# Routing records scattered all behind the last attention step

## The diff under test

The table that names how many scatters are issued up to which unit of the last step is emptied. `place_records(RECORDS_AT[n])` is then called in no unit, and the call behind the loop issues all 64.

```diff
@@ -490,7 +490,7 @@
 
 BLOCKS = D // 32
 LINKS, LINKS_1 = 21, 14
-RECORDS_AT = {15: 3, 16: 6, 17: 9, 18: 11, 19: 13}
+RECORDS_AT = {}
 NEWTON = 11
 RSQRT_SEED = 0x5F3759DF
 EXPONENTIALS_AT = {14: 0, 17: 1}
```

## What the kernel has to compute

```python
mod = (_silu(L0_c) @ L0_wmod).reshape(L0_c.shape[0], 6, 1, -1)
...
h = _layernorm(x, axis=-1) * (1 + ca) + sa
x = x + ga * _L0_attn_ref(h, L0_attn_Wqkv_w, L0_attn_Wqkv_b)
h = _layernorm(x, axis=-1) * (1 + cb) + sb
x = x + gb * _L0_ffn_ref(h, L0_ffn_gate_w, L0_ffn_Wg, ...)

def _routing(x2d, gate_w):
    logits = x2d @ gate_w.T
    rw = jax.nn.softmax(logits.astype(jnp.float32), axis=-1)
    scores = jax.nn.sigmoid(logits.astype(jnp.float32))
    _, sel = jax.lax.top_k(scores, TOP_K)
    w = jnp.take_along_axis(rw, sel, axis=-1)
    w = w / w.sum(axis=-1, keepdims=True)
    return (w.astype(x2d.dtype), sel)
```

## Where the time went without the edit

| | |
|---|---|
| median of 3 runs | 1512.64 us (1511.06 to 1518.11) |
| profiled execution | 1522.61 us, its span 1520.9 us |
| TensorE busy | 1392.9 us (92%) |
| VectorE busy | 961.1 us (63%) |
| ScalarE busy | 652.6 us (43%) |
| GpSimd busy | 499.4 us (33%) |
| mean granted TensorE clock | 0.926 |
| the 64 scatters of records (L845) | started from 857.1 to 943.1 us, median 958 ns each |

### One profiled run, no edit

The page is one execution under the profiler, slowest core; times in us unless marked ns, Lnnn a source line. Parts: engine busy times, 40 slices in busy tenths (PEclk is TensorE's granted clock), DMA queues, the critical chain, the costliest instruction groups (busy, mean ns, idle before and its releaser), DMA issues. The chain is left out here.

```text
span 1520.9 us, 22094 instructions
## 1 busy us (share of the span) xinstructions
PE 1392.9 (92%) x7193; PEld 838.4 (55%) x7193; DVE 961.1 (63%) x1564; ACT 652.6 (43%) x1190; POOL 499.4 (33%) x517
## 2 busy tenths in 40 slices
PE   8799988999999999999998940699999999999996
PEld 6344435434343434343444320488888888888885
DVE  2666756656566666666668771566676667667765
ACT  2232210555555555555554400444554454455443
POOL 1222130113121212121211476354455545544544
PEclk9989995899999999999998975799999999999998
DMA  9522237405051313132101340567667666776766
GB/s 300 204 86 85 72 116 153 106 14 106 22 140 29 84 35 78 44 69 50 35 1 37 131 147 1 144 134 195 181 182 185 161 176 169 197 200 162 196 171 159
DMA packets 110783, 180.96 MB, mean 119 GB/s; under 512 B 32354, under 2 KB 59490, under 8 KB 106498
## 3 DMA queue, kind: packets, MB, share of 16 engines
q1 hardware_dynamic: 89826, 136.85, 31.8%
q0 software_dynamic: 20896, 43.34, 13.3%
HBM read 131.52 MB, written 48.09 MB: 118 GB/s over the span
## 5 line engine op out<-in xcount | busy, mean ns | idle before, releaser
L909 DVE TENSOR_REDUCE max_part<-m_bank 128x2 f32<-128x1024 f32 (+2 forms) x320 | 326.0, 1061 | 222.3 <-PE m_bank L1206 157.4
L886 ACT ACTIVATE probs<-s_bank 128x512 f32<-128x512 f32 (+3 forms) x640 | 307.8, 533 | 287.8 <-PE s_bank L1247 286.6
L1263 PE MATMUL o_bank<-probs,v_all 128*33 128x512 f32 (+3 forms) x1280 | 274.3, 552 | 0.0
L1532 POOL DMA_INDIRECT out<-y_sb,rows_i x96 | 179.2, 1867 | 183.0 <-DVE y_sb L1645 161.7
L1247 PE MATMUL s_bank<-q_st,k_st 98*128 98x512 f32 (+3 forms) x640 | 229.8, 432 | 5.5 <-ACT probs L886 2.8
L1247 PEld LDWEIGHTS s_bank<-q_st,k_st 98*128 98x128 f32 x640 | 105.8, 190 | 157.1 <-issue 89.4
L1715 PE MATMUL gu<-x_p,w_gu_p 128*128 128x320 f32 x1152 | 175.6, 310 | 2.8 <-DVE x_p L1615 2.8
L1715 PEld LDWEIGHTS gu<-x_p,w_gu_p 128*128 128x128 f32 x1152 | 172.9, 189 | 7.5 <-DVE x_p L1615 3.0
L804 POOL TENSOR_SCALAR_AFFINE_SELECT probs<-probs 128x256 f32<-128x256 f32 x128 | 52.0, 406 | 301.3 <-ACT probs L886 300.3
L1510 POOL DMA_INDIRECT x_g<-x_norm,rows_g x102 | 104.7, 1026 | 101.9 <-issue 87.1
L1263 PEld LDWEIGHTS o_bank<-probs,v_all 128*33 128x33 f32 x1280 | 62.1, 112 | 121.4 <-issue 108.2
(11 more groups left out here) (186 smaller groups left out, 1809.0 us busy)
## 6 DMA issues: line engine op xcount, KB each, us to landing
w_gu<-in_w_gu SPq DMA_DIRECT2D x35, 768.0 KB, 5.0
q_st<-qk_parts SPq DMA_DIRECT2D x48, 256.0 KB, 7.9
k_st<-qk_parts SPq DMA_DIRECT2D x48, 256.0 KB, 8.6
w_d<-in_w_d SPq DMA_DIRECT2D x35, 256.0 KB, 5.5
w_d<-in_w_d SPq DMA_DIRECT2D x70, 128.0 KB, 5.8
c_gu<-in_w_gu_s SPq DMA_DIRECT2D x17, 512.0 KB, 9.5
qk_parts<-part_hi SPq DMA_DIRECT2D x32, 256.0 KB, 2.5
qk_parts<-part_lo SPq DMA_DIRECT2D x32, 256.0 KB, 2.8
```

The costliest lines, as they stand in the source:

```text
L886: nc.scalar.activation(probs[:, blk % KEEP_P, q0:], s_bank[:, h, q0:], ACT.Exp, scale=DH ** -0.5).then_inc(s_exp, 1)
L909: nc.vector.tensor_reduce(max_part[:, :, i, c], m_bank[:, u % 2, :, 0:w], AX.X, ALU.max).then_inc(s_red, 1)
L1263: last = nc.tensor.matmul(o_bank[64 * h:64 * h + DH + 1, c % 2, q0:], v_all[:, kt + j, 2 * st + h, :], probs[:, (4 * n + 2 * j + h) % KEEP ...
L1532: nc.gpsimd.indirect_dma_start(out=d["out"], out_offset=bass.IndirectOffsetOnAxis(ap=rows_i[b][0:m, j, 0:1], axis=0), in_=y_sb[b][0:m, j, ...
```

## Measured

Change in run time: +1.0%.

| | before | changed |
|---|---|---|
| median | 1514.36 us (6 runs, 1511.06 to 1518.11) | 1529.74 us (6 runs, 1526.84 to 1532.83) |
| ratio to before | | 1.0103, 95% interval 1.0084 to 1.0122 |
| profiled execution | 1522.61 us, span 1520.9 us | 1526.84 us, span 1525.1 us |
| mean granted TensorE clock in it | 0.926 | 0.943 |

A forecast was written before the change was run, and what follows sets the result against it. The prediction took GpSimd's serial scatter issue between attention and experts as the bound: 13 x 1.263 = 16.4 us more, less 0.4 us given back, so +16.0 us and 1528.6 us, between 1525 and 1533 us.

The forecast's parts named there:

- What bounds the stretch: Between attention and experts, GpSimd's serial issue of 64 scatters was to set the time, about 1.26 us a scatter.
- The size of the added row: Behind the last attention step, 13 more scatters at 1.263 us each were to lengthen GpSimd's row by 16.4 us.
- What comes back: In the last attention units, P·V and the residual were to start earlier without scatters ahead of the last masks: 0.4 us.
- No new waits: In the scatter row, chunk 3's records, ready at 911.84 us, were to delay nothing; the expert stage was to stay unchanged.
- The way to no slowdown: Scatters in the last units delay attention so much that the row ends where it did: about 1513 us; within 0.5%, chance 0.04.

## Looking back

### Why the prediction was right

**What bounds the stretch.** The forecast said that between attention and experts the kernel waits for GpSimd, which issues 64 scatters one by one. That held. In the kernel before, the row of scatters behind the last residual (GpSimd's last addition to the tokens in attention) has 51 and takes from 879.66 to 944.10 us; VectorE's routing is done at 919.89 us and TensorE and ScalarE run nothing from 912 to 950 us. With 13 scatters left out of the changed kernel altogether, and so 51 behind the residual, it took 1512.25 us beside 1513.76 us of the kernel before (ratio 0.9982, interval 0.9960 to 1.0005): the slowdown was gone, and not by a shorter expert stage (568.7 us from its first gather to the end, 565.2 us before). That is the main cause: 13 more scatters in GpSimd's row, which nothing overlaps. The Trainium skill, "DMA: Bandwidth & Descriptors", section "SWDGE vs HWDGE vs iDMA", says that DMAs issued from GpSimd have their descriptors computed by software on its own cores. What the trace shows fits that: GpSimd is held some 0.96 us for each indirect DMA.

**The size of the added row.** The forecast was 13 x 1.263 = 16.4 us. The trace has 17.2 us from the last score products to the last scatter: 16.4 us, and 0.8 us because four scatters of the row took 1.05 to 1.43 us in place of 0.96 us, where the row of before had one such. The length of the row is not what sets their number: the kernel with 13 scatters left out has four in a row of 51. The medians moved by 15.4 us (interval of the ratio 1.0084 to 1.0122, so 12.7 to 18.5 us), in which both sizes lie.

**What comes back.** Here the prediction had a term that missed, a small one: it counted 0.4 us for masks that would no longer stand behind a scatter. It is 0. In the kernel before the last two masks ran without idle time behind a scatter and ended 1.55 us behind the start of unit 19's last score products; in the changed one they end 1.40 us behind it. The 0.15 us did not reach the end, because TensorE was still busy with unit 18's products at that point: in the kernel before these masks were done at 874.38 us, by 874.7 us only the eight products of unit 18 had started, and all 16 of units 18 and 19 ran without idle time in 2.35 us, before and after. The last residual starts 5.02 us behind these score products before and 5.03 us after. With only the two scatters between the masks and the two behind them moved, this distance was again 5.02 us. With 13 extra scatters put among the units of the changed kernel it was 5.01 us, and the last of the 64 real ones started as long behind these score products as without them (87.56 and 87.52 us). So the places in the units were not only cheap but free. That kernel's time doesn't show it: its median was 1533.43 us, 3.7 us above the changed kernel's. In its trace 1.1 us more stands between the last scatter and the first gather, which goes with 77 scatters in place of 64; the rest stands ahead of the last units and in the expert stage and is not explained.

**No new waits.** As forecast, no scatter of the row waits for its records (0.30 or 0.31 us stands before each), and the stages around the row keep their length: 12.55 us from the last scatter to the first gather (12.57 us before), 565.0 us from there to the end (565.2 us before). That last agreement is closer than the stretch is steady: in the traces of four other variants it took 566.7 to 570.9 us, and no run tells why.

**The way to no slowdown.** The forecast named one: scatters in the last units hold attention back so much that their removal pays for the longer row. The free places refute it for the schedule of before. Scatters can hold attention back in another schedule: with 16 scatters in one row ahead of the masks of unit 18, TensorE waited 5.27 us for the masks, and that kernel took 1516.29 us (ratio 1.0011, interval 0.9988 to 1.0034), not the 3.8 us less that three scatters fewer behind the step would have given. The last residual started 12.49 us behind the last score products and not 5.02 us.

**The estimate of the time.** 1528.6 us was forecast from a first median of 1512.64 us; 1529.74 us was measured, with the kernel before at 1514.36 us over six runs. The move, +16.0 us forecast and +15.4 us measured, is the better comparison. That the two agree to 0.6 us is in part luck: the move is known to 12.7 to 18.5 us only, and in the traces the row grew by 17.2 us, 1.2 us more than the sum had.

### What to carry to other kernels

Look for the engine that issues indirect DMAs one by one, and count its row by pieces: each of them is worth its issue and the gap before it (1.26 us here) as soon as the others have nothing to do, and nothing while its engine would idle anyway. Fill gaps of that engine with such pieces only up to the next instruction for which another engine waits: nine scatters ahead of the masks and four around them cost nothing, sixteen ahead of them shortened the row by three scatters (3.8 us) and made attention 7.5 us later, of which the medians, 2.5 us apart with an interval that holds zero, show only that the 3.8 us were not gained. Compare two traces from a common mark near the change, and not by their spans, when the granted clock of the two executions differs in a stretch that the change doesn't touch.

### What the runs showed of the hardware

A short wait of TensorE cost more than its length. Where it waited 5.27 us for late masks in the kernel with sixteen scatters in one row, the granted clock was 1.00 before the wait and 0.50 in the stretch behind it, the lower of its two levels, 1.2 GHz in place of 2.4 GHz; the 16 products there took 4.48 us and not 2.35 us. Attention thus ended 7.5 us late for a wait of 5.27 us. The Trainium skill, "TensorE: Matmul & The Clock Gate", section "Part 1: The HAM clock gate (the "warmup" mystery)", says that the clock gate has two states, half rate and full rate, chosen by how busy the engine has recently been. The 0.50 and 1.00 of these stretches agree.

The profiled execution of the kernel before showed 0.95 granted from 300 to 800 us where every other profiled kernel here showed 1.00, and was at the last units some 12.8 us later than the changed kernel. Its mean over the span was 0.926; in 25 other executions of the same kernel it was 0.943 to 0.948, so the level belongs to that execution and not to the kernel. What set it is not told by these runs.

The issue of a scatter isn't of one length: in each kernel most took 0.95 to 0.97 us, and a few 1.01 to 1.44 us, one in the last row of the kernel before and four or five in that of the others. The last scatter of the row so started 0.9 to 1.2 us later than 1.263 us apiece gives, and 0.3 us later in the kernel before. No run here tells why.

The time from the last scatter's issue to the first gather goes with the number of scatters issued in all: 11.45 us with 51, 12.44 to 12.57 us with 64 in four traces, 13.65 us with 77. It was the same whether 48 or all 64 of them stood in the last row (12.53 and 12.55 us). The runs show that it grows, by an estimated 0.085 us for each scatter, and not what in the transfers takes it.
